# Another order of the queues, and other steps for some pieces, in the merged self-attention and key/value stage of a decoder layer

### What does this kernel compute?

```python
# x, ctx: (32, 64, 512) f32, i.e. T = 2048 tokens; all products keep f32 accuracy
x = x + self_attn(layernorm(x), w_qkv, b_qkv, w_dense, b_dense)   # 32 heads of 16, 8 kv heads, rope, causal
def cross(q_in, key, value, pos, mask, Wq, Wk, Wv, Wo):           # 32 heads of 128, 8 kv heads
    q = rope((q_in @ Wq) ...);  k = rope((key @ Wk) ...);  v = value @ Wv
    attn = softmax(where(mask == 0, -1e9, q @ k.T / sqrt(128)))
    return (attn @ v) @ Wo
x = x + cross(layernorm(x), ctx, ctx, pos, mask, Wq, Wk, Wv, Wo)
x = x + ffn(layernorm(x))                                         # silu(x Wg.T) * (x Wu.T) @ Wd.T
```

### What does the change do?

It edits the table of steps and the five orders, and nothing else: the same pieces run with the same instructions. In `AT`, the first chunks of weights move from steps 2, 2 to 1, 1 and the fifth and sixth from 5, 5 to 4, 4; the load of the rope tables for the keys (`cs`, 512 KB) from 0 to 3; the projection of the self-attention's values (`v`) from -4 to -7, with its lag raised from 0 to 2 on PE and from 1 to 2 on DVE; the spreads of the keys and a few others by one to three steps. On SP, `ct_next` (the load of the next piece of `ctx`) goes from first to last and `cs` from last to first.

```diff
-            "dense": (16, 17, 18, 19),
+            "dense": (15, 17, 18, 19),
             "y": (17, 18, 19, 20),
             "ln": (-10, -10, -10, -9),
-            "lnT": (-10, -10, -8, -7),
+            "lnT": (-10, -9, -8, -7),
             "proj": (-6, -6, -3, 1, 5),
-            "spread": (-3, -3, -1, 5),
-            "v": (-4,),
+            "spread": (-4, -1, 2, 6),
+            "v": (-7,),
             "v_turn": (1,),
             "ct": (2, 2, 3, 3),
-            "ct_next": (-1, 0, 9, 11),
-            "ck": (6, 7, 8, 9, 12, 12, 15, 15),
+            "ct_next": (-1, -1, 10, 13),
+            "ck": (6, 7, 8, 9, 12, 12, 14, 15),
             "cv": (3, 4, 5, 5, 11, 13, 14, 16),
-            "w": (2, 2, 3, 3, 5, 5, 8, 9, 9, 10, 10, 11, 11, 12, 14, 14),
-            "cs": (0,),
+            "w": (1, 1, 3, 3, 4, 4, 8, 9, 9, 10, 10, 11, 12, 12, 13, 15),
+            "cs": (3,),
         }
         ON_SP = (
-            ("ct_next", "ct_next", 0),
+            ("cs", "cs", 0),
             ("w", "w", 0),
             ("spread", "spread", 0),
             ("krope", "ck", 2),
             ("cv_out", "cv", 1),
-            ("cs", "cs", 0),
+            ("ct_next", "ct_next", 0),
         )
         ON_PE = (
-            ("v_turn", "v_turn", 0),
-            ("v", "v", 0),
             ("pv", "unit", 2),
             ("turn", "unit", 1),
+            ("v_turn", "v_turn", 0),
+            ("lnT", "lnT", 0),
+            ("proj", "proj", 0),
             ("score", "pair", 0),
+            ("ck", "ck", 0),
             ("dense", "dense", 0),
-            ("lnT", "lnT", 0),
+            ("v", "v", 2),
             ("y", "y", 0),
-            ("ck", "ck", 0),
-            ("proj", "proj", 0),
             ("cv", "cv", 0),
         )
         ON_ACT = (
             ("lnT_out", "lnT", 1),
             ("krope", "ck", 3),
+            ("w", "w", 0),
+            ("v_turn_out", "v_turn", 0),
+            ("ck_out", "ck", 1),
+            ("proj_out", "proj", 1),
             ("dense_out", "dense", 1),
-            ("w", "w", 0),
-            ("proj_out", "proj", 1),
+            ("cv_out", "cv", 1),
             ("exp_odd", "odd", 0),
-            ("ck_out", "ck", 1),
-            ("cv_out", "cv", 1),
             ("turn", "unit", 1),
             ("exp_even", "even", 0),
-            ("v_turn_out", "v_turn", 0),
             ("ct_out", "ct", -1),
             ("rope_hi", "proj", 2),
         )
         ON_POOL = (
             ("rope_lo", "proj", 4),
-            ("lnT_out", "lnT", 0),
+            ("lnT_out", "lnT", 6),
+            ("proj_out", "proj", 2),
+            ("krope", "ck", 2),
             ("w", "w", 0),
-            ("krope", "ck", 2),
-            ("proj_out", "proj", 1),
             ("ck_out", "ck", 1),
         )
         ON_DVE = (
             ("exp_odd", "odd", 0),
+            ("exp_even", "even", 0),
+            ("rope_lo", "proj", 3),
             ("lnT_out", "lnT", 1),
-            ("v_turn_out", "v_turn", 1),
             ("krope", "ck", 3),
             ("ct_out", "ct", 0),
-            ("exp_even", "even", 0),
-            ("v_out", "v", 1),
-            ("rope_lo", "proj", 3),
+            ("rope_lo_rest", "proj", 4),
+            ("ck_out", "ck", 1),
+            ("proj_out", "proj", 1),
+            ("ln", "ln", 0),
             ("dense_out", "dense", 1),
             ("y_out", "y", 1),
-            ("rope_lo_rest", "proj", 4),
-            ("proj_out", "proj", 1),
+            ("v_turn_out", "v_turn", 0),
             ("norm", "norm", 0),
-            ("ck_out", "ck", 1),
-            ("ln", "ln", 0),
+            ("v_out", "v", 2),
             ("turn", "unit", 1),
         )
```

### What does the profiler show before the change?

One profiled execution on the slowest core, in us unless ns is written; L12 is line 12 of the kernel. 1 busy time (PEld: TensorE's weight loads), 2 busy tenths in 40 slices (PEclk: granted clock), 3 DMA queues, 4 the chain that ended last, 5 costly groups with the idle time before them and its releaser, 6 DMA issues. The chain is left out here.

```text
span 1851.5 us, 35908 instructions
## 1 busy us (share of the span) xinstructions
PE 1717.1 (93%) x11984; PEld 1269.1 (69%) x11984; DVE 1184.9 (64%) x1875; ACT 1119.5 (60%) x2845; POOL 868.2 (47%) x662
## 2 busy tenths in 40 slices
PE   4689899898866999999999999999999789999998
PEld 3467677677655777777777777777777545555555
DVE  7467677677655555564565555455565677787786
ACT  2478587686735565565556556556556466666664
POOL 0246364462613454454454445445445056666664
PEclk9699999999988999999999999999999899999999
DMA  7123333233240111110111101011101021111102
GB/s 245 61 92 126 94 103 110 75 115 104 87 140 21 40 46 34 45 46 11 45 45 34 45 23 57 23 45 39 41 23 35 29 64 43 44 40 42 37 0 91
DMA packets 101543, 113.00 MB, mean 61 GB/s; under 512 B 11969, under 2 KB 69953, under 8 KB 100801
## 3 DMA queue, kind: packets, MB, share of 16 engines
q1 hardware_dynamic: 96448, 110.18, 18.4%
q10 hardware_dynamic: 4992, 1.48, 0.3%
HBM read 87.52 MB, written 24.12 MB: 60 GB/s over the span
## 5 line engine op out<-in xcount | busy, mean ns | idle before, releaser
L1442 ACT ACTIVATE pr_x<-psX,mx_x 128x64 f32<-128x64 f32 x512 | 152.8, 325 | 220.4 <-DVE mx_x L1519 220.4
L1483 POOL TENSOR_TENSOR pr_x<-pr_x,rinv_x 128x512 f32<-128x512 f32 x64 | 66.9, 1046 | 401.7 <-DVE rinv_x L1525 401.7
L114 PE MATMUL psX<-xtx_h,wq_h 128*128 128x512 f32 x512 | 213.8, 418 | 3.9 <-issue 3.9
L1474 POOL TENSOR_TENSOR swx<-swx,sinx 128x512 f32<-128x512 f32 x128 | 173.6, 1356 | 88.2 <-ACT swx L1425 86.6
L114 PE MATMUL psX<-wo_h,ot_h 128*128 128x512 f32 x512 | 206.3, 403 | 0.0
L116 PE MATMUL psX<-xtx_h,wq_l 128*128 128x512 f32 x512 | 201.6, 394 | 0.0
L115 PE MATMUL psX<-xtx_l,wq_h 128*128 128x512 f32 x512 | 201.6, 394 | 0.0
L115 PE MATMUL psX<-wo_l,ot_h 128*128 128x512 f32 x512 | 200.0, 391 | 0.0
L116 PE MATMUL psX<-wo_h,ot_l 128*128 128x512 f32 x512 | 199.5, 390 | 0.0
L1477 POOL TENSOR_TENSOR t1x<-t1x,swx 128x512 f32<-128x512 f32 x128 | 179.9, 1406 | 18.7 <-POOL swx L1474 0.4
L1685 PE MATMUL psF<-xtf_h,wgu 128*128 128x512 f16 x448 | 171.7, 383 | 10.8 <-ACT gate_a L1730 3.8
(11 more groups left out here) (204 smaller groups left out, 4714.6 us busy)
## 6 DMA issues: line engine op xcount, KB each, us to landing
w_raw<-in_wv SPq DMA_DIRECT2D x32, 256.0 KB, 3.8
w_raw<-in_wk SPq DMA_DIRECT2D x32, 256.0 KB, 3.1
v_scratch<-v_out SPq DMA_DIRECT2D x32, 256.0 KB, 2.9
k_scratch<-k_out SPq DMA_DIRECT2D x32, 256.0 KB, 2.9
stage_x<-in_wq SPq DMA_DIRECT2D x32, 256.0 KB, 2.6
k_x<-k_scratch SPq DMA_DIRECT2D x32, 256.0 KB, 3.0
v_x<-v_scratch SPq DMA_DIRECT2D x32, 256.0 KB, 3.2
stage_x<-in_wo SPq DMA_DIRECT2D x32, 256.0 KB, 2.6
```

The costliest lines, as they stand in the source:

```text
L114: nc.tensor.matmul(out, wh, xh, start=first, stop=False)
L1442: last = nc.scalar.activation(pr[:, o:o + S], psS[n][:, c * S:(c + 1) * S], ACT.Exp, bias=mx[:, n * 8 + c:n * 8 + c + 1], accum_out=sums[: ...
L1474: nc.gpsimd.tensor_tensor(sw[:, o:o + GT], sw[:, o:o + GT], sinx[:, c:c + GT], ALU.mult).then_inc(s_t2.sem, 1)
```

### How long did it take before?

| what | value |
|---|---|
| time, median of 3 runs | 1854.9 us (1849.71 to 1855.86) |
| the profiled execution | 1853.26 us, span 1851.5 us |
| busy in the span | PE 1717.1, DVE 1184.9, ACT 1119.5, POOL 868.2 us |
| mean granted clock of PE | 0.971 |
| stretch of the stage of the change | about 50 to 540 us of the span |
| PE busy from 120 to 520 us | 370.8 of 400 us |

### What happened to the run time?

Change in run time: -0.62%.

| what | before | after |
|---|---|---|
| median of 6 runs | 1855.22 us | 1842.26 us |
| range of the runs | 1849.71 to 1855.87 us | 1839.92 to 1844.15 us |
| ratio, 95% interval | | 0.9938 [0.9921, 0.9955] |
| profiled execution, its span | 1853.26, 1851.5 us | 1840.26, 1838.5 us |
| busy PE, DVE, ACT, POOL | 1717.1, 1184.9, 1119.5, 868.2 us | 1712.7, 1192.9, 1118.9, 872.9 us |

The change made the kernel faster by 0.6%, some 12 us. All of it comes from the stage of the change. From the end of the first stage's last matmul to the first transposes of the cross-attention, this stage took 501.0 us before (43.3 to 544.35 us of the trace) and 487.0 us after (45.1 to 532.10 us). What follows took 1307.2 and 1306.4 us.

A forecast was written before the change was run, and what follows sets the result against it. The prediction took PE as the limit of this stage, busy for 370.8 of 400 us, so only waits could go. Its sum was 1854.9 - 9 - 2 + 2, about 1846 us, range 1834 to 1859 us.

The forecast's parts named there:

- this hole: At the turns' seams, PE waits three times, 12.3 us in all, for the low part of a value-weight chunk.
- the 9 and 2 of the sum: PE at the seams: 9 us of waits won back, and 2 us from the clock that no longer falls.
- the gain of the loading side: Value-weight loads at the seams: three quarters of 12.3 us back, 9 us, plus 2 us from the clock.
- the first chunks a step sooner: Weight chunks at the seams: splitting the first ones a step sooner helps win back 9 of 12.3 us.
- the stores out of the way: SP queue: next loads pass cs and the last key and value stores, about 1 MB, some 6 us.
- the cost of the new orders: Dense piece and pv on PE: 2 us lost to the step's own norm and the wait for DVE's last piece.
- The rival: DVE and ACT orders delay scores and pta_l, 1.5 us in each of 12 waits, 18 us: 1864 us; slower, chance 0.18.

The follow-up runs named there:

- the loading side alone: The kernel before with only SP's order and the steps of w, cs and ct_next as after the change: 1839.74 us, ratio 0.9928 to before.
- the loading side put back: The kernel after with only SP's order and the steps of w, cs and ct_next as before the change: 1885.66 us, ratio 1.0174 to before.

### Why the prediction came out right in sum, and where its terms were off

The prediction was 1846 us in a range of 1834 to 1859, faster with a chance of 0.6. Measured were 1842.26 us, 0.9938 [0.9921, 0.9955] of before.

**The main cause.** On SP, the transfer queue, the loads of the third and fourth value-weight chunks no longer stand behind the 512 KB load of the rope tables (`cs`), nor behind a queue held by `ct_next`, which waits until DVE has split ctx. Moving only those two (cs three steps later, ct_next last on SP, with three of its four steps moved by one or two) took the kernel to 0.9885 [0.9869, 0.9902] of before, 21 us; PE's wait for the value weights fell from 12.3 to 0.4 us. cs alone gave 0.9929, ct_next and SP's order alone 0.9932, and each of them halved that wait. In both single moves a part of the delay stays: with cs alone moved, SP issued the chunks no sooner (8.5 us after ACT's last split, 8.7 before), but they landed after 3.9 us in place of 5.0; with ct_next alone they were issued 3.7 us sooner but took 7.0 us to land; with both it was 4.0 and 4.3 us, and ACT had no wait at the first seam.

**What was right.** The prediction named this hole, once a turn, and put it down to SP stopping at ct_next and then issuing cs ahead of the chunks. The runs show both.

**What the change itself got of it.** PE's three holes at the seams shrank from 12.3 to 7.4 us, 4.9 us where 9 were expected. Yet PE's idle time in the three full turns fell by 8.2 us and its busy time by 2.4 us, close to the 9 and 2 of the sum. The rest came from other waits there: 3.4 us for the spread of the self-attention's keys and 3.5 us less for pta_l (7.2 to 3.7), against 2.3 us of new short waits for cta_l. The nearness of these terms is therefore luck.

**A size that was off: the gain of the loading side.** The prediction took three quarters of the 12.3 us, 9 us, and 2 us for the clock. The two moves alone gave 21.5 us of the stage. In three turns PE's idle time fell by 12.5 us (24.5 to 11.9), about the whole wait. The same matmuls took 4.9 us less (315.1 to 310.3), with the granted clock of the three turns going from 0.97, 0.99 and 0.98 to 0.98, 1.00 and 1.00. The lead-in ahead of these turns, which the sum didn't count, gave another 3.5 us, of which 2.5 us is shorter matmuls at a granted clock of 0.84 in place of 0.81, and the tail 0.6 us.

**A step that was wrong: the first chunks a step sooner as part of the gain.** With the loading side alone, the chunks at their new steps cost 8 us by the ratios (0.9928 against 0.9885 with their old steps) and 5.0 us of the stage. The three full turns of these two kernels are alike (322.9 and 322.2 us), and what differs is the lead-in (101.2 and 97.1 us), where ACT splits two chunks ahead of the first odd exp. That this order is what costs there is argued from the timeline, not shown by a run of its own; 2.9 of these 4.1 us are longer matmuls, at a granted clock of 0.80 against 0.84. With cs still ahead of the loads, the same new steps cut PE's wait for the value weights from 6.5 to 3.6 us, as the prediction meant, but the lead-in lost 3.1 us and the stage was no shorter (490.0 and 489.6 us). They do pay in the changed kernel: put back there, they made it 16 us slower (1.0025 against 0.9938), with a new wait of 5.0 us for key-weight chunks. So they repair a part of what the new orders break.

**A step that wasn't needed: the stores out of the way.** The prediction counted key and value stores, with cs, as 1 MB to be passed. With cs and ct_next moved and the chunks at their old steps, both key stores and the value store are still issued ahead of w_raw, ACT doesn't wait for it at all at the first seam, and PE waits 0.4 us for the value weights in the whole stage.

**A term that was mis-sized: the cost of the new orders.** The prediction set 2 us against the gain, for the first dense piece and for pta_l. No wait before the first dense piece shows after the change, and pta_l in fact fell, from 13.5 to 10.3 us. The cost came in cta_l, 2.7 to 13.5 us, since ACT's new order puts the chunks ahead of `dense_out`, so that a late chunk now holds the dense piece too: 7.4 us of it are the three holes at the seams. The orders alone, with the loads as before, made the kernel 34 us slower (1.0184 [1.0151, 1.0217]); the key spread at its new steps alone cost 6 us (1.0031 [1.0014, 1.0048]). In the whole change, all that isn't cs, ct_next and SP's order gives back about 10 us of the 21 (0.9938 against 0.9885; 7.5 of 21.5 us by the stage). So a gain taken at half its size (11 for 21 us) and a cost at a fifth (2 for 10 us) made a sum that came out 4 us high. The two errors cancel for the most part, and that is luck.

**The rival,** 1864 us by stalls in scores and 1.5 us more in each of 12 waits like those for pta_l, showed in no run in this form. Even with the loading side put back, where the changed kernel took 1885.66 us, pta_l stood at 12.4 us against 13.5 before; the loss was in cta_l, 25.3 us. So the new orders can cost far more than the rival said, by another path: a late chunk that holds the dense piece.

**What stays open.** The self-attention's value projection, with its new lags one step sooner on PE and two on DVE, was run only together with the orders, never alone, so its share isn't known. On SP, ct_next's place and steps and cs's place at the head of its step were moved together, so it isn't shown how much each of them gives. Nor is it shown which of the four engines' orders costs most.

The Trainium skill, DMA: Bandwidth & Descriptors, section "Issuing engines are not separate DMA queues", says that DMAs started by the scalar, sync or gpsimd engine all run on the same 16 DMA engines and interleave there. By that, 512 KB issued shortly before a load delay it even when the issue itself is short. The traces agree: issuing cs takes SP 0.68 us, but moving it alone cut the chunks' time from issue to landing at the first seam from 5.0 to 3.9 us, and ACT's wait for w_raw from 5.06 to 3.12 us.

### What carries over to other kernels?

In a queue that is served in order, look at what stands ahead of the late transfer, not only at when it could start: here the load that waits for another engine was better last in its step, and the large load that wasn't needed yet better behind the small ones that were. When a change moves many things at once, split it by queue: here one queue's order and the steps of two kinds of load were worth 21 us, and the rest took about 10 us of it back. A wait that changes its name has not gone; add up the idle time of the limiting engine over whole periods, and test the parts, since here the table of waits alone pointed to the wrong part.

### What did the runs show that was not expected?

- The first stage, the same in all kernels, ended between 43.3 and 46.7 us in the profiled executions (before 43.3, after 45.1, the loading side alone 46.7). That is as much as some effects here, so lengths of the stage were compared from that end on. What follows the stage took 1305.9 to 1307.7 us, but 1303.3 us in the run with cs and ct_next moved and nothing else; its code is the same, and the cause of these 3 us is open. That run's 21 us rest on the stage as well, 21.5 us.
- The parts don't add up. The chunks' steps cost 5.0 us of the stage with the old orders of the compute engines and save 15.8 us with the new ones; the new orders, with the new key spread and the steps that go with them, cost 26 us with the chunks at their old steps (0.9885 to 1.0025) and at the new ones a difference that the runs don't resolve (0.9928 and 0.9938).
- Two small moves, each of which leaves the hole half open with a wait of 2.4 us at most, were worth 10.4 and 11.4 us of the stage, and both together 21.5 us: in the stage these two do add up.
